# Three maxima over partitions: a TensorE transpose and a VectorE maximum in place of a GpSimd instruction

**Profiler page.** How to read it: one execution, slowest core, us unless ns; L and a number is a source line. 1 busy time by engine, 2 the same in 40 slices (tenths; PEclk the granted TensorE clock), 3 DMA queues, 4 the chain that set the end, 5 groups by cost and what they waited for, 6 DMA issues and landing times. The chain is left out here.

```text
span 675.2 us, 9643 instructions
## 1 busy us (share of the span) xinstructions
PE 582.0 (86%) x3280; PEld 328.2 (49%) x3280; DVE 502.5 (74%) x718; ACT 318.4 (47%) x377; POOL 184.5 (27%) x160
## 2 busy tenths in 40 slices
PE   2889777999998899999999833999999909999998
PEld 2644535656646567565574521444444403444443
DVE  6568864988879888798677864689999719794262
ACT  1327157162362523625326134877777619565440
POOL 1007145160251421514204210000000530742272
PEclk9898978999999999999999975999999967999999
DMA  9903000520010010100101135577776767698763
GB/s 307 372 12 115 0 1 15 200 83 17 0 62 0 1 64 1 64 0 0 63 0 63 63 132 196 192 282 288 278 279 261 298 240 269 245 411 314 255 231 142
DMA packets 37088, 98.14 MB, mean 145 GB/s; under 512 B 2624, under 2 KB 3392, under 8 KB 32448
## 3 DMA queue, kind: packets, MB, share of 16 engines
q1 hardware_dynamic: 37056, 97.72, 38.9%
HBM read 55.77 MB, written 41.94 MB: 145 GB/s over the span
## 5 line engine op out<-in xcount | busy, mean ns | idle before, releaser
L1059 PE MATMUL ps<-h_sb,w_q 128*128 128x512 bf16 (+1 forms) x512 | 116.7, 383 | 2.4 <-ACT h_sb L1082 1.3
L1304 PE MATMUL ps<-w_q,h_q 128*128 128x512 bf16 x448 | 96.9, 379 | 0.0
L1059 PEld LDWEIGHTS ps<-h_sb,w_q 128*128 128x128 bf16 x512 | 49.3, 99 | 58.9 <-issue 4.9
L526 ACT ACTIVATE prob<-ps 77x1024 f32<-77x1024 f32 x64 | 62.6, 1018 | 24.5 <-PE ps L359 24.5
L1304 PEld LDWEIGHTS ps<-w_q,h_q 128*128 128x128 bf16 x448 | 43.8, 98 | 52.9
L900 POOL TENSOR_TENSOR c_lo<-c_sb,c_hi 128x512 fp32r<-128x512 f32 x32 | 45.1, 1424 | 84.9 <-ACT c_hi L539 84.9
L562 ACT ACTIVATE q_hi<-ps,bq_sb 128x512 fp32r<-128x512 f32 x32 | 22.0, 688 | 97.1 <-PE ps L320 97.1
L1097 ACT ACTIVATE xo<-ps,b1s,sc 128x1024 f32<-128x1024 f32 x48 | 57.8, 1205 | 18.6 <-PE ps L1059 17.5
L1167 DVE TENSOR_REDUCE hmax<-xo 128x1024 f32 (+1 forms) x48 | 57.2, 1213 | 11.6 <-ACT xo L1097 11.6
L909 POOL TENSOR_TENSOR x<-x,bo_gate 128x512 f32<-128x512 f32 (+1 forms) x32 | 45.1, 1417 | 73.7 <-DVE xn L658 70.0
L1382 POOL TENSOR_TENSOR xo<-xo,b2s 128x512 f32<-128x512 f32 x32 | 47.3, 1507 | 60.5 <-DMA xo<-x_dram 41.7
(11 more groups left out here) (126 smaller groups left out, 1047.8 us busy)
## 6 DMA issues: line engine op xcount, KB each, us to landing
h_dram<-xo SPq DMA_DIRECT2D x48, 512.0 KB, 2.7
h_sb<-h_dram SPq DMA_DIRECT2D x16, 1024.0 KB, 10.3
x<-in_x SPq DMA_DIRECT2D x8, 1024.0 KB, 5.3
x_dram<-x SPq DMA_DIRECT2D x8, 1024.0 KB, 3.9
xo<-x_dram SPq DMA_DIRECT2D x8, 1024.0 KB, 4.8
x<-h_dram SPq DMA_DIRECT2D x8, 1024.0 KB, 7.5
out<-xo SPq DMA_DIRECT2D x7, 1024.0 KB, 4.4
x<-in_w_t SPq DMA_DIRECT2D x1, 4096.0 KB, 19.9
```

The source lines that it names most:

```text
L526: nc.scalar.activation(prob[0:NK, p % SLOTS, :].rearrange("p (s n) -> p s n", s=2), ps[0:NK, 2 * (p % 2):2 * (p % 2) + 2, :], ACT.Exp).the ...
L1059: mm = nc.tensor.matmul(ps[:, 2 * (m % 2) + s, :], w1_q[:, k, m * P:(m + 1) * P], xq_t[:, one(2 * j + s), k, :], start=(k == 0), stop=(k = ...
L1304: mm = nc.tensor.matmul(ps[:, 4 * s + t, :], h_q[:, s, m, t * P:(t + 1) * P], w2_q[:, m, :], start=(m == 0), stop=(m == MF - 1))
```

**Starting point.**

- measured, median of 3: 674.81 us
- profiled execution: its time; the span of its profile: 677.12 us; 675.2 us
- busy in the span: PE, PEld, DVE, ACT, POOL: 582.0, 328.2, 502.5, 318.4, 184.5 us
- PE busy in 430 to 515 us (`hidden`): 84.84 of 85.00 us
- PE busy in 547 to 558 us; granted clock: 0.00 of 11.00 us; 0.50
- PE busy in 567 to 580, 580 to 600, 600 to 640 us (`output`): 13.00, 20.00, 40.00 us, all of it
- granted clock in 400 to 413, 413 to 430, 430 to 515 us: 0.50, 0.68, 1.00
- one f32 transpose of 128x128 on PE (line 310), mean: 294 ns

**Computes.**

```python
def _quant_per_tensor(x):
    scale = jnp.maximum(jnp.max(jnp.abs(x)), MIN_RANGE) / QP      # QP = 127, MIN_RANGE = 1e-6
    return (_ste_round(x / scale), scale)

def _qlinear(x2d, w, b):
    xq, sx = _quant_per_tensor(x2d)
    wq, sw = _quant_per_tensor(w)
    out = jnp.matmul(xq, wq.T) + b[None, :]
    return out * (sw * sx)

def _L0_ffn_ref(x, w1, b1, w2, b2):                               # w1 (2048, 512), w2 (512, 2048)
    h = _qlinear(x.reshape(-1, D), w1, b1)
    h = jax.nn.gelu(h, approximate=False)
    return _qlinear(h, w2, b2).reshape(B, N, -1)

x = x + jnp.tanh(g_xattn[0]) * _L0_xattn_ref(_layernorm(x), ctx_1024, ctx_1024, ...)   # x (2, 2048, 512)
x = x + jnp.tanh(g_ffn[0]) * _L0_ffn_ref(_layernorm(x), w1, b1, w2, b2)
```

**Change tried.** The three `partition_all_reduce` of `hidden` and `output` are gone. In their place TensorE transposes the column, read with a stride of zero as 128 equal columns, into a PSUM bank, so that each partition holds all 128 values, and VectorE takes the maximum along the row. For W2 the transpose stands in TensorE's order after slice m = 1 of the last step, and VectorE's part after its reduction of slice m = 0. The fourth maximum, in the attention block, stays as it is.

```diff
--- before.py
+++ after.py
@@ -985,7 +985,7 @@
         w2_in = sem("w2_in")
         b2_in = sem("b2_in")
         xmax_on = sem("xmax_on")
-        xmax_all = sem("xmax_all")
+        xmax_mm = sem("xmax_mm")
         xs_on = sem("xs_on")
         w1_wide = sem("w1_wide")
         y_on = sem("y_on")
@@ -997,10 +997,10 @@
         hmax_on = sem("hmax_on")
         h_out = [sem(f"h_out{s}") for s in range(RING)]
         w2max_on = sem("w2max_on")
-        w2max_all = sem("w2max_all")
+        w2max_mm = sem("w2max_mm")
         w2_rounded = sem("w2_rounded")
         w2_done = sem("w2_done")
-        T0, T1 = 4, 5
+        T0, T1, TX, TW = 4, 5, 6, 7
 
         def one(j):
             return j if isinstance(j, int) else bass.ds(j, 1)
@@ -1060,9 +1060,15 @@
                                                       xq_t[:, one(2 * j + s), k, :], start=(k == 0),
                                                       stop=(k == KD - 1))
                         mm.then_inc(h_mm, 1)
+                        if last and m == 1:
+                            pe.wait_ge(w2max_on, MF + 1)
+                            nc.tensor.transpose(ps[:, TW, 0:P], sc[:, 5:6].to_broadcast([P, P]),
+                                                sh.ident[:]).then_inc(w2max_mm, 1)
                         if m in T_AT and not last:
                             transposes(PT * (j + 1) + T_AT.index(m), T_AT.index(m))
 
+                pe.wait_ge(xmax_on, 2)
+                nc.tensor.transpose(ps[:, TX, 0:P], sc[:, 0:1].to_broadcast([P, P]), sh.ident[:]).then_inc(xmax_mm, 1)
                 for u in range(PT):
                     transposes(u, u)
                 step(0, True, False)
@@ -1123,7 +1129,9 @@
                 nc.vector.tensor_tensor(xmax[:], sh.amax2[:], sh.rstd2[:], ALU.mult).then_inc(xmax_on, 1)
                 dve.wait_ge(xmax_on, 1)
                 nc.vector.tensor_reduce(sc[:, 0:1], xmax[:], AX.X, ALU.max).then_inc(xmax_on, 1)
-                dve.wait_ge(xmax_all, 1)
+                dve.wait_ge(xmax_mm, 1)
+                nc.vector.tensor_reduce(sc[:, 1:2], ps[:, TX, 0:P], AX.X, ALU.max).then_inc(xmax_on, 1)
+                dve.wait_ge(xmax_on, 3)
                 nc.vector.tensor_scalar(sc[:, 2:3], sc[:, 1:2], MIN_RANGE, 1.0 / QP, ALU.max,
                                         ALU.mult).then_inc(xs_on, 1)
                 dve.wait_ge(xs_on, 1)
@@ -1165,6 +1173,14 @@
                         n = MF * j + m
                         dst = hmax[:, n:n + 1] if isinstance(n, int) else hmax[:, bass.ds(n, 1)]
                         nc.vector.tensor_reduce(dst, src, AX.X, ALU.max, apply_absolute_value=True).then_inc(hmax_on, 1)
+                        if last and m == 0:
+                            dve.wait_ge(w2max_mm, 1)
+                            nc.vector.tensor_reduce(sc[:, 6:7], ps[:, TW, 0:P], AX.X, ALU.max).then_inc(w2max_on, 1)
+                            dve.wait_ge(w2max_on, MF + 2)
+                            nc.vector.tensor_scalar(sh.sw2[:], sc[:, 6:7], MIN_RANGE, 1.0 / QP, ALU.max,
+                                                    ALU.mult).then_inc(w2max_on, 1)
+                            dve.wait_ge(w2max_on, MF + 3)
+                            nc.vector.reciprocal(sc[:, 7:8], sh.sw2[:]).then_inc(w2max_on, 1)
                         if m in W2_AT and not last and not isinstance(j, int):
 
                             k = bass.ds((j - 1) * (MF // 2) + W2_AT.index(m), 1)
@@ -1182,22 +1198,11 @@
                     step(j, False)
                 dve.wait_ge(w2max_on, MF)
                 nc.vector.tensor_reduce(sc[:, 5:6], w2m[:], AX.X, ALU.max).then_inc(w2max_on, 1)
-                dve.wait_ge(w2max_all, 1)
-                nc.vector.tensor_scalar(sh.sw2[:], sc[:, 6:7], MIN_RANGE, 1.0 / QP, ALU.max,
-                                        ALU.mult).then_inc(w2max_on, 1)
-                dve.wait_ge(w2max_on, MF + 2)
-                nc.vector.reciprocal(sc[:, 7:8], sh.sw2[:]).then_inc(w2max_on, 1)
                 step(NJ - 1, True)
 
             @block.gpsimd
             def _(pool):
-                pool.wait_ge(xmax_on, 2)
-                nc.gpsimd.partition_all_reduce(sc[:, 1:2], sc[:, 0:1], P, RMAX).then_inc(xmax_all, 1)
-
-
-                pool.wait_ge(w2max_on, MF + 1)
-                nc.gpsimd.partition_all_reduce(sc[:, 6:7], sc[:, 5:6], P, RMAX).then_inc(w2max_all, 1)
-                pool.wait_ge(w2max_on, MF + 3)
+                pool.wait_ge(w2max_on, MF + 4)
                 for q in range(4):
                     w = w2_raw[:, 4 * q:4 * q + 4, :]
                     nc.gpsimd.tensor_scalar(w, w, sc[:, 7:8], MAGIC, ALU.mult, ALU.add).then_inc(w2_rounded, 1)
@@ -1221,7 +1226,7 @@
         b2s = sb("b2s", [P, D])
 
         hs_on = sem("hs_on")
-        hmax_all = sem("hmax_all")
+        hmax_mm = sem("hmax_mm")
         h_rnd_first = sem("h_rnd_first")
         hq_first = sem("hq_first")
         h_rnd = sem("h_rnd")
@@ -1298,6 +1303,8 @@
                     for t in range(TT):
                         if not isinstance(j, int):
                             pe.wait_ge(out_on, TT * u + t - 7)
+                        if isinstance(j, int) and t == TT - 1:
+                            pe.wait_ge(hs_on, 2)
                         for m in range(MF):
                             if t == 0 and m % MQ == 0:
                                 pe.wait_ge(hq_on, NQ * (u - 1) + m // MQ + 1)
@@ -1306,6 +1313,8 @@
                         mm.then_inc(y_mm, 1)
 
 
+                pe.wait_ge(hs_on, 1)
+                nc.tensor.transpose(ps[:, 7, 0:P], hs[:, 0:1].to_broadcast([P, P]), sh.ident[:]).then_inc(hmax_mm, 1)
                 for m in range(MF):
                     pe.wait_ge(hq_first, m + 1)
                     for t in range(TT):
@@ -1335,14 +1344,16 @@
             @block.vector
             def _(dve):
                 nc.vector.tensor_reduce(hs[:, 0:1], sh.hmax[:], AX.X, ALU.max).then_inc(hs_on, 1)
-                dve.wait_ge(hmax_all, 1)
+                dve.wait_ge(hmax_mm, 1)
+                nc.vector.tensor_reduce(hs[:, 1:2], ps[:, 7, 0:P], AX.X, ALU.max).then_inc(hs_on, 1)
+                dve.wait_ge(hs_on, 2)
                 nc.vector.tensor_scalar(hs[:, 2:3], hs[:, 1:2], MIN_RANGE, 1.0 / QP, ALU.max,
                                         ALU.mult).then_inc(hs_on, 1)
-                dve.wait_ge(hs_on, 2)
+                dve.wait_ge(hs_on, 3)
                 nc.vector.reciprocal(hs[:, 3:4], hs[:, 2:3]).then_inc(hs_on, 1)
                 nc.vector.scalar_tensor_tensor(hs[:, 4:5], hs[:, 2:3], sh.sw2[:, 0:1], sh.gate[:, 1:2], ALU.mult,
                                                ALU.mult).then_inc(hs_on, 1)
-                dve.wait_ge(hs_on, 4)
+                dve.wait_ge(hs_on, 5)
 
                 def rounded(j, s):
 
@@ -1372,9 +1383,7 @@
 
             @block.gpsimd
             def _(pool):
-                pool.wait_ge(hs_on, 1)
-                nc.gpsimd.partition_all_reduce(hs[:, 1:2], hs[:, 0:1], P, RMAX).then_inc(hmax_all, 1)
-                pool.wait_ge(hs_on, 5)
+                pool.wait_ge(hs_on, 6)
                 with pool.Fori(0, NJ) as j:
                     for s in range(2):
                         pool.wait_ge(x1_in[s], 16 * j + 16)
```

**After the run.** The kernel now needs 2.6% less time.

The changed kernel takes 655.5, 656.12 and 659.56 us in three runs against a median of 673.94 us over four runs before: a ratio of 0.9741, 95% interval 0.9702 to 0.9781. So it is 2.6% faster, by about 17.5 us (by the interval 14.8 to 20.1 us). (A fourth run took 1557.13 us; it is left out of the comparison, and nothing here explains it.) The profiled execution of after is the one of 655.5 us, its span 653.6 us against 675.2 us. That is 21.6 us, more than the medians differ by: the profiled execution before was a long one (677.12 us), the one after the shortest.

A forecast was written before the change was run, and what follows sets the result against it. TensorE was taken to bound the two MLP passes, with the kernel standing still between them. The terms 8.7 + 8.7 + 2.2 - 1.2 = 18.4 us take 674.8 to 656.4 us, range 652.5 to 660.

The forecast's parts named there:

- GpSimd's turning to the maximum and back: Around the MLP maxima: GpSimd's turning, not the maximum, is the price; about 0.9 us replaces about 9.6 us.
- First maximum: Maximum of x, before the hidden pass: column ready at 400.60, GpSimd runs at 409.79; 8.7 us saved, all on the path.
- Third maximum: Maximum of h, before the output pass: column ready at 547.24, GpSimd at 556.45; 8.7 us saved, on the path.
- GpSimd, turned back late for the rounding of W2: Hidden pass: GpSimd starts rounding W2 about 10 us earlier, no longer ends the pass; about 2.2 us saved.
- TensorE's wait for VectorE's column of W2: Last hidden step, after m = 1: TensorE stands for the column and transpose, about 1.2 us lost.
- the 680 us: Strongest way to slower: wait in last hidden step drops TensorE to 1.2 GHz, adding 24 us; slower by over 0.5%: 0.02.
- The clock in the shorter gaps: Gaps before the hidden and output passes: the clock falls to its lower level in the shorter ones as well.
- The earlier bias addition in the output pass: Output pass: GpSimd's earlier start on the bias gains nothing, as TensorE runs there without a break.

The follow-up runs named there:

- the kernel with the third maximum alone: Against the kernel before, only the maximum of h, at the start of the output pass, goes over TensorE; 666.92 us, ratio 0.9856.

**Why the prediction was right.**

The forecast was 656.4 us (652.5 to 660) from 674.8 us; the kernel takes 655.5 to 659.6 us, 0.9741 of the time before (0.9702 to 0.9781). The mechanism it named, GpSimd's turning to the maximum and back, is the one that the runs show; one term was too small, and when the turning happens was left out.

In the two MLP blocks the maximum behind it ran after 9.9 to 10.9 us of "issue", idle time of GpSimd for which the profile shows no releaser. For the maxima of x and of h the turn stood first in GpSimd's order of the block, and VectorE, TensorE and then ScalarE stood for it: VectorE waited 9.60 us for the maximum of x and 9.62 us for that of h, while the maximum itself took 0.38 us. The new way, a transpose on TensorE and a maximum on VectorE, takes 0.9 us. Shown by this run: with the maxima of x and W2 on the new way, that of h left on GpSimd, and an unread one put ahead of it at the end of GpSimd's work in the block before, the maximum of h came 0.10 us after its column and the kernel took 657.3 us, the gain of the whole change within the noise (0.972 of the time before against 0.9741). With an ordinary copy, which nobody reads, in the old place of the maximum of x, that copy ran 0.06 us after its release. So neither the block's start nor the maximum's own work cost the time.

The Trainium skill, GPSIMD Engine Reference, Instruction dispatch, states that the first call to a freshly loaded GpSimd kernel pays a load of about 6 us with no visible instruction in the profile. The trace agrees that it is invisible ("issue"), and in the attention block nearly in the size: 5.53 us ahead of the maximum of W1 before. In the MLP blocks it shows more: 9.89 us from GpSimd's last rounding to the unread maximum, 10.05 and 10.24 us in the kernel before. Nothing here explains the two sizes.

**Point by point.**
- First maximum, 8.7 us expected: from the column's reduction to the first matmul 20.36 us became 11.67 us, 8.69 us less. With this one replaced alone the kernel was faster by 1.5%.
- Third maximum, 8.7 us expected: from the column's reduction to the first matmul 11.55 us became 2.67 us, 8.88 us less. With this one replaced alone, too, the kernel was 1.4% faster.
- GpSimd, turned back late for the rounding of W2, no longer ends the first MLP pass, 2.2 us expected: 2.70 us measured. This term was too small. It was taken from the ends of GpSimd's and VectorE's last instructions (546.21 and 543.99); but the step to the next block took 0.81 us after GpSimd and takes 0.33 us after VectorE, so nearly the whole idle time of 3.03 us fell away. With only the maximum of h replaced, and so the turn back before W2's rounding left in, it stayed at 3.00 us.
- TensorE's wait for VectorE's column of W2 inside the last step of `hidden`, 1.2 us against the change: 1.24 us. With the transpose two slices later ScalarE's wait for slice 2 fell from 1.75 to 0.52 us, that for slice 4 rose to 0.63 us, and 1.12 us came back. It was the place, not the transpose.
- No loss of clock inside that step: no sign of the 680 us that a fall to 1.2 GHz would have brought. ScalarE's waits were 0.52 us again one slice later, and the granted clock was 1.00 from 508 to 535 us.
- The clock in the shorter gaps, expected at its lower level: it still fell. Ahead of `hidden` it was 0.50 from 402 to 413 us. Ahead of the output pass it fell late: 0.95 from 535 to 538 us, where the long gap before had 0.50 throughout. At the start of the output pass it was 0.61 from 538 to 542 us, its lower level for most of that stretch (0.67 from 558 to 567 us before), and the first matmuls of the pass follow each other at 0.43 us in both kernels, as their weight loads show.
- The earlier bias addition in the output pass: it began at 544.18 instead of 575.58 and gained nothing; from the second chunk's matmuls to the end it is 100.11 us against 100.17 us.

The four terms measured make 8.69 + 8.88 + 2.70 - 1.24 = 19.0 us, the forecast 18.4 us, and the measured times differ by about 17.5 us (14.8 to 20.1 us): the total cannot tell 18.4 from 19.0 us, the trace can. The profiled spans differ by 21.6 us; the rest is 1.59 us in the untouched attention block, 1.28 us in the first matmuls of the output pass and -0.30 us in two other stretches. The 1.59 us are not the change's. The 1.28 us are not shown to be: the first matmuls of the output pass took 16.56 us behind a short gap and 15.38 us behind a long one in other runs.

**What the prediction did not say.** It called the price a turn to the maximum and back, and left open when the turn runs. Read as "it follows the data", that gave two wrong expectations: that the turn would move to the maximum of W2 once the one of x was gone (no gain from that one alone; measured 667.1 us against 676.52 us), and that an unread maximum would delay W2's rounding (659 us; measured 656.54 us). The turn does not wait for the data of the instruction that it precedes. It runs when GpSimd's order reaches it, and costs nothing where GpSimd has 10 us to wait anyway behind it. In the kernel before, W2's maximum came 0.10 us after its column with 108 us of waiting in front; that fits either reading, as no turn stands between two maxima.

What stands ahead of the turn does hold it up. In the output pass of the kernel before, GpSimd was idle from 556.83 us, the scaled bias `b2s` was there at 564.19 us, and the first bias addition began 11.39 us after that:

```profile
563.71 0.48 DVE L1366 TENSOR_SCALAR b2s<-b_sb,hs 128x512 f32<-128x512 f32 x1
...
575.58 4.97 POOL L1382 TENSOR_TENSOR xo<-xo,b2s 128x512 f32<-128x512 f32 x4 [18.75 <-issue]
```

**What to carry to other kernels.**

Where a GpSimd instruction shows 5 to 12 us of "issue" before a short piece of work, look for a turn between kinds of instruction: what GpSimd did just before, what waits stand ahead of the turn in its order, and whether anyone waits for it. Either take another engine for it (a transpose of a stride-zero column and a VectorE maximum: 0.9 us), or issue the same kind once, unread, where no engine needs GpSimd. With the second way for the maximum of h and the first for the other two the kernel was 2.8% faster, with the first for all three 2.6%, the same within the noise. The second way had no room ahead of the maximum of x: GpSimd's last ordinary instruction ended at 399.74 us, and the column was ready at 400.60 us. A step that another engine is put into needs a place in that engine's order where its data is already there: two slices later saved 1.1 us.

**What else the runs showed.**

The turn back to ordinary instructions shows 11.5 to 11.8 us where the rounding follows a maximum at once, and nothing after a wait of 101.64 us.

The fourth maximum, that of W1 in the attention block, is on GpSimd in every kernel here, and its turns are shorter: 5.53 to 5.91 us of "issue" to it and 6.65 to 7.27 us back. From the timeline of before:

```profile
69.53 0.38 POOL L941 PARTITION_ALL_REDUCE wmax<-wmax  x1 [5.53 <-issue]
...
69.95 0.15 DVE L844 TENSOR_SCALAR sw<-wmax 128x1 f32<-128x1 f32 x1 [1.89 <-POOL wmax L941]
...
77.06 0.19 POOL L883 TENSOR_SCALAR ve<-mv 128x4 f32<-128x4 f32 x1 [7.14 <-issue]
```

VectorE waits 1.89 us for it. Why the turns are shorter there, no run shows.

The first bias addition of the output pass took 10.44 us after the change; on the mean one took 1.5 us before. Timeline of after, then of the kernel with the third maximum alone:

```profile
543.84 4.86 DVE L1364 TENSOR_SCALAR x<-x,hs 128x2048 f32<-128x2048 f32 x4
544.18 10.44 POOL L1391 TENSOR_TENSOR xo<-xo,b2s 128x512 f32<-128x512 f32 x1 [18.32 <-DVE b2s L1377]
...
548.63 4.86 DVE L1364 TENSOR_SCALAR h_sb<-h_sb,hs 128x2048 f32<-128x2048 f32 x4
```

```profile
555.16 10.43 POOL L1386 TENSOR_TENSOR xo<-xo,b2s 128x512 f32<-128x512 f32 x1 [9.50 <-DVE b2s L1372]
```

It begins while VectorE rounds `h` from 543.84 to 553.49 and ends about 1.1 us after that; before the change GpSimd began at 575.58, behind VectorE's rounding, and four additions took 4.97 us. The first eight took 12.8 us in the three kernels in which they began behind the rounding, and 22.0 us in the five in which they began beside it. GpSimd's busy time on that line rose from 47.3 to 56.5 us. The Trainium skill, SBUF — State Buffer, on the two separate sides of SBUF, states that VectorE in some modes and GpSimd share a pair of ports that one holds for a whole instruction while the other blocks. The trace fits (10.44 us beside the rounding, about 1.2 us without), but no run took the rounding away or changed its form, so that the ports are the cause stays open. It costs nothing here: TensorE runs on without a break.
